# Batch 0 partly in split form, and batch 1's x requested ahead of a weight load, in a category-conditioned residual kernel

### Which function is being tuned?

```python
# x: (128, 128, 512) f32; ids: (128,) in 0..30; W: (32, 512, 512) f32; b: (32, 512) f32
out = x + einsum('bti,bio->bto', x, W[ids]) + b[ids][:, None, :]
```

### What does the change do?

Three things change. Batch 0's chunks 0 and 1 stay plain float32 (`RAW` = 2), and chunks 2 and 3 are computed as six float32r products into the same accumulation; ScalarE and VectorE therefore split only half of batch 0's x early. The other half, which only the general path for batch 0 reads, is split after batch 1's (`s_xb`). VectorE splits the weight chunks in the order 0, 2, 3, 1 (`LOW`), and batch 1 takes its chunks in that order. SyncE issues the first half of category 1's weights after batch 1's x, not before it.

```diff
--- before.py
+++ after.py
@@ -32,6 +32,8 @@
     LA = 2
     WS = KT * D
     W1 = ((0, 2), (2, KT))
+    RAW = 2
+    LOW = (0, 2, 3, 1)
 
     with ExitStack() as ctx:
         def sb(name, shape, dt):
@@ -97,6 +99,7 @@
         s_wh = sem("s_wh")
         s_w = sem("s_w")
         s_raw = sem("s_raw")
+        s_xb = sem("s_xb")
         s_xh = sem("s_xh")
         s_pt = sem("s_pt")
         s_xl = sem("s_xl")
@@ -163,7 +166,6 @@
             eng.load(first, low1[0:1, 0:1])
             x_load(eng, 0, bass.ds(eng.snap(first, min_val=0, max_val=C * B - 1) % B, 1))
             eng.dma_start(raw(0, 3, KT), W[0, :, 3 * D:]).then_inc(s_w0[2], 16)
-            w1_load(0)
             eng.wait_ge(s_tab, 1)
             ahead = table(eng, "la", tbc, B, 0, B - 1)
             behind = table(eng, "st", tbc, B, 0, B - 1)
@@ -172,13 +174,14 @@
             def load(i):
                 b = ahead(i)
                 if i == NX:
-                    eng.wait_ge(s_xl, 1)
+                    eng.wait_ge(s_xb, 2)
                     eng.wait_ge(s_mm, 2)
                 elif i > NX:
                     eng.wait_ge(s_pt, i - NX)
                 x_load(eng, i, bass.ds(b, 1))
 
             load(1)
+            w1_load(0)
             load(2)
             load(3)
             bias_load(eng, 0, 1, s_b0[0])
@@ -276,13 +279,17 @@
             eng.wait_ge(s_one, 3)
             eng.activation(spare[:, :], ones[:, 0:1], ACT.Copy)
 
+            def high_0(k0, k1, done):
+                eng.wait_ge(s_x[0], 16)
+                eng.activation(xh[:, 0, k0:k1, :], xs[:, 0, k0:k1, :], ACT.Copy).then_inc(done, 1)
+
             def high(i):
                 eng.wait_ge(s_x[i % NX], 16 * (i // NX + 1))
+                if i == NH:
+                    eng.wait_ge(s_xb, 2)
                 if i >= NH:
                     eng.wait_ge(s_mm, i - NH + 2)
                 eng.activation(xh[:, i % NH, :, :], xs[:, i % NX, :, :], ACT.Copy).then_inc(s_xh, 1)
-                if i == 0:
-                    return
                 if i >= NT:
                     eng.wait_ge(s_xl, i - NT + 1)
                 eng.activation(pT[i % NT][:, :, :], xs[:, i % NX, :, :], ACT.Copy).then_inc(s_pt, 1)
@@ -290,9 +297,11 @@
             for k in range(KT):
                 eng.wait_ge(s_ri, k + 1)
                 eng.activation(wh[:, chunk(0, k, k + 1)], raw(0, k, k + 1), ACT.Copy).then_inc(s_rh, 1)
-                if k == 1:
-                    high(0)
-            for i in range(1, B):
+                if k == RAW - 1:
+                    high_0(RAW, KT, s_xh)
+            high(1)
+            high_0(0, RAW, s_xb)
+            for i in range(2, B):
                 high(i)
         @block.vector
         def _(eng):
@@ -328,25 +337,28 @@
 
             def low(i):
                 eng.wait_ge(s_xh, i + 1)
-                if i == 0:
-                    eng.tensor_tensor(xl[:, 0, :, :], xs[:, 0, :, :], xh[:, 0, :, :].bitcast(f32),
-                                      ALU.subtract).then_inc(s_xl, 1)
-                    return
                 eng.wait_ge(s_pt, i)
                 eng.tensor_tensor(xl[:, i % NH, :, :], pT[i % NT][:, :, :], xh[:, i % NH, :, :].bitcast(f32),
                                   ALU.subtract).then_inc(s_xl, 1)
+
+            def low_0(k0, k1, done):
+                eng.tensor_tensor(xl[:, 0, k0:k1, :], xs[:, 0, k0:k1, :], xh[:, 0, k0:k1, :].bitcast(f32),
+                                  ALU.subtract).then_inc(done, 1)
 
             def low_w(k):
                 eng.wait_ge(s_rh, k + 1)
                 eng.tensor_tensor(wl[:, chunk(0, k, k + 1)], raw(0, k, k + 1), wh[:, chunk(0, k, k + 1)].bitcast(f32),
                                   ALU.subtract).then_inc(s_wd, 1)
 
-            low_w(0)
-            low_w(1)
-            low(0)
-            low_w(2)
-            low_w(3)
+            for k in LOW[:1]:
+                low_w(k)
+            eng.wait_ge(s_xh, 1)
+            low_0(RAW, KT, s_xl)
+            for k in LOW[1:]:
+                low_w(k)
             low(1)
+            eng.wait_ge(s_xb, 1)
+            low_0(0, RAW, s_xb)
             eng.wait_ge(s_tab, 1)
             eng.tensor_scalar(tv[:, :], tbc[:, :], 1.0, float(D), ALU.subtract, ALU.mult).then_inc(s_tab, 1)
             eng.wait_ge(s_bat, 2)
@@ -392,6 +404,7 @@
             warm(1, 256)
 
             HH, HL, LH = 0, 1, 2
+            first = [(p, k) for p in (HH, HL, LH) for k in LOW]
             early = [(p, k) for p in (HH, HL, LH) for k in range(KT)]
             plain = [(p, k) for p in (LH, HL, HH) for k in range(KT)]
             pair = {HH: (xh, wh), HL: (xh, wl), LH: (xl, wh)}
@@ -403,13 +416,15 @@
                 eng.wait_ge(s_xh, i + 1)
                 if i >= NA:
                     eng.wait_ge(s_fin, i - NA + 1)
+                if i == 0:
+                    eng.wait_ge(s_xb, 2)
                 for n, (p, k) in enumerate(order):
-                    if (p, k) == (LH, 0):
+                    if p == LH and order[n - 1][0] != LH:
                         eng.wait_ge(s_xl, i + 1)
                     if i == 1 and p == HH:
                         eng.wait_ge(s_rh, k + 1)
                     if i == 1 and p == HL:
-                        eng.wait_ge(s_wd, k + 1)
+                        eng.wait_ge(s_wd, LOW.index(k) + 1)
                     xp, wp = pair[p]
                     mm = eng.matmul(pA[i % NA][:, :], xp[:, i % NH, k, :], wp[:, bass.ds(at + k * D, D)],
                                     start=(n == 0), stop=(n == 3 * KT - 1))
@@ -417,10 +432,20 @@
 
             with eng.If_lt(lowest, B):
                 eng.wait_ge(s_x[0], 16)
-                for k in range(KT):
+                for k in range(RAW):
                     eng.wait_ge(s_ri, k + 1)
-                    mm = eng.matmul(pA[0][:, :], xs[:, 0, k, :], raw(0, k, k + 1),
-                                    start=(k == 0), stop=(k == KT - 1))
+                    eng.matmul(pA[0][:, :], xs[:, 0, k, :], raw(0, k, k + 1), start=(k == 0), stop=False)
+                eng.wait_ge(s_xh, 1)
+                for p, k in ((HH, 2), (LH, 2), (HH, 3), (LH, 3), (HL, 2), (HL, 3)):
+                    if p == HH:
+                        eng.wait_ge(s_rh, k + 1)
+                    if (p, k) == (LH, 2):
+                        eng.wait_ge(s_xl, 1)
+                    if p == HL:
+                        eng.wait_ge(s_wd, LOW.index(k) + 1)
+                    xp, wp = pair[p]
+                    mm = eng.matmul(pA[0][:, :], xp[:, 0, k, :], wp[:, chunk(0, k, k + 1)],
+                                    start=False, stop=(p, k) == (HL, 3))
                 mm.then_inc(s_mm, 1)
                 eng.wait_ge(s_tab, 1)
                 eng.matmul(pA[1][:, 0:1], fill[:, 0:128], fill[:, 0:1], start=True, stop=True).then_inc(s_raw, 1)
@@ -433,7 +458,7 @@
             eng.wait_ge(s_tab, 1)
             row(0)
             for i in range(1, B):
-                batch(i, row(i), early if i < 6 else plain)
+                batch(i, row(i), first if i == 1 else early if i < 6 else plain)
 
 
 def kernel(x, itok_B_0_30, L0_cond_W, L0_cond_b):
```

### What does the profiler show before the change?

How to read it: one execution, slowest core, us unless ns; L and a number is a source line. 1 busy time by engine, 2 the same in 40 slices (tenths; PEclk the granted TensorE clock), 3 DMA queues, 4 the chain that set the end, 5 groups by cost and what they waited for, 6 DMA issues and landing times.

```text
span 362.2 us, 6828 instructions
## 1 busy us (share of the span) xinstructions
PE 356.0 (98%) x1552; PEld 290.5 (80%) x1552; DVE 173.6 (48%) x277; ACT 146.5 (40%) x261; POOL 268.4 (74%) x147
## 2 busy tenths in 40 slices
PE   8899999999999999999999999999999999999996
PEld 3588888888888888888888888888888888888884
DVE  6745455445445445445445445444444544544542
ACT  4444244434434244434434434434434334434420
POOL 3887999897449598799973999799979899934000
PEclk9899999999999999999999999999999999999999
DMA  7999998999786998889998899989998999865532
GB/s 208 370 375 319 385 362 309 327 362 344 281 286 216 368 333 286 300 307 372 339 318 271 278 361 335 339 290 373 318 330 288 357 347 328 328 205 182 195 116 89
DMA packets 43381, 109.51 MB, mean 302 GB/s; under 512 B 4817, under 2 KB 4818, under 8 KB 38610
## 3 DMA queue, kind: packets, MB, share of 16 engines
q1 hardware_dynamic: 37730, 70.01, 54.4%
q0 software_dynamic: 5328, 38.28, 30.7%
q10 hardware_dynamic: 288, 0.79, 0.6%
HBM read 75.50 MB, written 33.55 MB: 301 GB/s over the span
## 4 chain that ended last, share of the span: by engine, by line
PE 98%; issue 1%; DVE 0%
PE pA L414 96%; PE pA L371 1%; PE pA L422 1%; DVE os L364 0%; PE pA L388 0%; DVE fill L306 0%; PE pS L381 0%; PE pS L380 0%; PE pS L390 0%; PE pA L426 0%
## 5 line engine op out<-in xcount | busy, mean ns | idle before, releaser
L364 DVE TENSOR_TENSOR os<-pA,bb 128x512 f32<-128x512 f32 x128 | 88.5, 691 | 177.4 <-PE pA L414 177.2
L283 ACT ACTIVATE xh<-xs 128x512 fp32r<-128x512 f32 x128 | 80.9, 632 | 198.6 <-PE pA L414 119.8
L262 POOL TENSOR_TENSOR wl<-wr,wh 128x2048 fp32r<-128x2048 f32 x30 | 138.7, 4622 | 2.5
L414 PE MATMUL pA<-wh,xh 128*128 x508 | 136.0, 390 | 1.8 <-issue 1.8
L414 PE MATMUL pA<-wl,xh 128*128 x508 | 136.5, 391 | 0.0
L414 PE MATMUL pA<-wh,xl 128*128 x508 | 136.4, 391 | 0.0
L414 PEld LDWEIGHTS pA<-wh,xh 128*128 128x128 f32 x508 | 95.6, 188 | 22.1 <-issue 2.3
L414 PEld LDWEIGHTS pA<-wh,xl 128*128 128x128 f32 x508 | 96.0, 189 | 20.0
L414 PEld LDWEIGHTS pA<-wl,xh 128*128 128x128 f32 x508 | 95.7, 188 | 20.0
L336 DVE TENSOR_TENSOR xl<-pT,xh 128x512 fp32r<-128x512 f32 x127 | 86.5, 681 | 5.7 <-ACT pT L288 5.6
L258 POOL TENSOR_SCALAR wh<-wr 128x2048 fp32r<-128x2048 f32 x30 | 57.5, 1917 | 40.8 <-PE pA L414 39.0
(11 more groups left out here) (43 smaller groups left out, 17.7 us busy)
## 6 DMA issues: line engine op xcount, KB each, us to landing
xs<-xt SPq DMA_DIRECT2D x128, 256.0 KB, 5.4
out<-os SPq DMA_DIRECT2D x128, 256.0 KB, 4.9
wr<-w POOLq DMA_DIRECT2D x29, 1024.0 KB, 7.5
bb<-bias POOLq DMA_DIRECT2D x7, 1024.0 KB, 9.4
wr<-w SPq DMA_DIRECT2D x2, 512.0 KB, 6.1
wr<-w SPq DMA_DIRECT2D x1, 1024.0 KB, 8.0
wr<-w ACTq DMA_DIRECT2D x1, 512.0 KB, 3.7
bb<-bias SPq DMA_DIRECT2D x2, 256.0 KB, 7.0
```

Source lines behind the costliest of these rows:

```text
L262: eng.tensor_tensor(wl[:, at], wr[:, c % NR, :], wh[:, at].bitcast(f32), ALU.subtract).then_inc(s_wp if c == 2 else s_w, 1)
L283: eng.activation(xh[:, i % NH, :, :], xs[:, i % NX, :, :], ACT.Copy).then_inc(s_xh, 1)
L364: eng.tensor_tensor(os[:, i % NO, :], pA[i % NA][:, :], bb[:, bass.ds(at, D)], ALU.add)._wait_ge(s_mm, i + 2).then_inc(s_fin, 1)
L414: mm = eng.matmul(pA[i % NA][:, :], xp[:, i % NH, k, :], wp[:, bass.ds(at + k * D, D)], start=(n == 0), stop=(n == 3 * KT - 1))
```

### What were the times without the change?

| | before |
|---|---|
| median of 3 runs | 362.85 us (362.52 to 364.73) |
| the profiled execution, its own time | 364.06 us |
| its span in the profile | 362.2 us |
| PE (matmul) busy | 356.0 us, 98% of the span |
| DVE / ACT / POOL busy | 173.6 / 146.5 / 268.4 us |
| HBM read and written over the span | 301 GB/s |
| chain that ended last | PE 98%, issue 1% |

### What was expected?

The prediction took the kernel to be bound by TensorE, with only the head able to give time back. An earlier start of batch 1 (1.5 us) plus the clock staying up (1.6 us) gave 3.1 us less: 359.8 us, range 358.8 to 361.7.

### Did it help?

Faster: a run takes 0.57% less time than it did.

| | before | after |
|---|---|---|
| median of 10 runs | 362.9 us (362.3 to 364.76) | 361.16 us (360.97 to 361.86) |
| the profiled execution, its own time | 364.06 us | 361.15 us |
| its span in the profile | 362.2 us | 359.3 us |
| mean granted clock over the span | 0.994 | 1.000 |

The ratio is 0.9943, with a 95% interval of 0.9922 to 0.9964: about 2 us less by means, 1.7 us by medians. The scatter says something too: some runs before lie near 364.5 us and the others near 362.6, while all runs after lie within 0.9 us.

A forecast was written before the change was run, and what follows sets the result against it.

The forecast's parts named there:

- X of batch 1 in at about 9.3 us, batch 1 starting near 10.1, 1.5 us saved.: Head: batch 1's x, loaded ahead of category 1's weights, lets batch 1 start near 10.1 instead of 11.58 us, saving 1.5 us.
- Replacing four plain float32 instructions by six float32r ones changes nothing while x is late.: Batch 0: 1.35 instead of 1.8 us of instructions, ending at about 9.4 us; no gain alone while batch 1's x is late.
- TensorE's pause between batch 0 and batch 1 shrinks from 1.8 to 0.7 us, the clock stays up, and this saves 1.6 us more.: Head: with the shorter pause the clock stays up, and batch 1 takes 2.7 instead of 4.31 us, saving 1.6 us.
- The later batches keep most of it; half is lost if x of batch 2 is late.: After batch 1: most of the 3.1 us stays; half is lost if batch 2's x is late or the clock falls.
- The delayed weights of categories 1 and 2 have time to spare.: Category 1's weights come about 1 us later, with slack until batch 6; otherwise stalls at batches 6 and 9, about 365 us.

### Why the direction and the range were right, and the size was not

The prediction was 359.8 us with a range of 358.8 to 361.7; measured were 361.16 us, inside the range but close to its upper end. It added two terms of about equal size, 1.5 us for an earlier start of batch 1 and 1.6 us for TensorE's clock. The main cause of the measured outcome is the first: batch 1's x is no longer queued behind 512 KB of weights. With this move alone the kernel took 361.51 us against 363.96 us without it. With the move undone and the rest of the change kept, batch 0's last two chunks as six float32r products, it took 364.88 us. (In these three kernels two waits are taken against constants in place of registers.)

- *X of batch 1 in at about 9.3 us, batch 1 starting near 10.1, 1.5 us saved.* Right, with a small slip: 9.3 plus the copy of 0.63 plus 0.3 us is 10.2, or 1.35 us saved. X was in at 9.04 and batch 1 started at 9.97, 1.6 us earlier than the 11.58 before. Between executions with the clock up, the medians fell from 362.62 us to 361.16 us, or 1.5 us. That this is just the term as it was put is partly luck: in the traces 1.6 us were won at the start, and about 0.4 us given back at batches 1, 2 and 9. The Trainium skill, "DMA: Bandwidth & Descriptors", section "Queues, rings and completion order", says that on each DMA engine the descriptors of one ring are consumed in the order in which they were put there. The trace agrees: a load of 256 KB issued at 6.4 us was ready 4.3 us later behind the weights, 2.66 us later ahead of them.
- *Replacing four plain float32 instructions by six float32r ones changes nothing while x is late.* Right in that it gains nothing, wrong in that it costs nothing. The split form alone took 364.88 us against 363.96 without it: batch 0 ends earlier, the pause gets longer, and the clock fell in 9 of 12 executions instead of 3 of 12. Next to the earlier load it is worth 0.2 us at most (361.64 against 361.86 us), less than the noise.
- *TensorE's pause between batch 0 and batch 1 shrinks from 1.8 to 0.7 us, the clock stays up, and this saves 1.6 us more.* This is the step that failed, by its size. The mechanism was right: the pause shrank to 0.4 us in the profile, no execution after showed a fallen clock, and eight matmuls on constant data put into the pause of the kernel before were enough to keep it up in 12 of 12. But the fall is not part of every execution of the kernel before. It came in 20 of 55 (mean clock 0.994 or 0.995). Where it came, the median was 364.64 instead of 362.62 us, so 2.0 us. Spread over all executions that is 0.36 x 2.0 = 0.7 us in the mean, and it moves the median of the 55 by only 0.2 us, to 362.84. Start and clock together, 1.5 + 0.7 = 2.2 us, agree with the ratio of 0.9943, which is 2.1 us of 363. The evidence lay in the profile before: the profiled execution took 364.06 us where the median was 362.85. A row taken from an execution 1.2 us above the median was charged in full to the median.
- *The later batches keep most of it; half is lost if x of batch 2 is late.* They kept it. X of batch 2 was late a little: batches 1 and 2 took 2.95 and 2.84 us, where the kernel before, in a profile with its clock up, took 2.84 and 2.72 us. The loss was 0.2 us and not half.
- *The delayed weights of categories 1 and 2 have time to spare.* Right for category 1. For category 2 the spare time is used up: its first batch started at 32.13 us, its first group of four matmuls took 1.01 instead of 0.91 us, and GpSimd went on from the wait that ends its preparation at 32.49 us, later than the 30.95 us before although TensorE was 2.9 us further on. What ended last there was not the split of the weights, done at 30.46 us, but a load of 512 KB of biases: GpSimd issued it at 21.86 us, 1.2 us later than before, and its wait for it ended near 31.95. This cost 0.15 us at most, without a fall of the clock, but the next such gain in the head would stall there.

The Trainium skill, "TensorE: Matmul & The Clock Gate", section "What's actually happening", says that the number of matmuls which run at the low clock at the start of a kernel differs from run to run. The traces agree, if a long weight load is taken as the sign of the low clock: in batch 0 none was longer than 190 ns in the kernel before, and in a trace with the earlier load alone three took 340 ns. The fall at batch 1 varies as well, in 20 of 55 executions of one program. Why one execution keeps its clock and the next does not is not shown by these runs. The length of the pause may be part of it: it was 1.80 us in the one trace with the fall, and 0.75 us in the trace of the kernel before with constants, which has none.

### What carries over to other kernels?

When a wait in the head ends with a load, look at what was issued ahead of that load on the same queue; moving the request of a bulk transfer behind it costs one line and here gave nearly all of the gain, while taking work off the engine that waits gave nothing by itself. Before a term is taken from a profile, set the profiled execution's own time beside the median: here a difference of 1.2 us was a fallen clock that most executions do not have. Such an event enters the sum with its frequency, and a change that removes the pause that invites it narrows the scatter more than it moves the median.

### What did the runs show of the hardware that was not expected?

**The pause before a fall.** In the kernel before, the clock fell in 20 of 55 executions, and TensorE paused 1.8 us in the one that was profiled; with the split form alone, whose pause is 0.7 us longer in the one pair of like profiles, it fell in 9 of 12; with the pause filled, or cut to 0.4 us or less as in the profiles of the whole change, in none of 12 and none of 22. The pauses of the other executions are not on record. In the profile of before the clock, on 1.00 through the pause, went to 0.50 about 1 us after the work had begun again at 11.58 us, and rose again near 16.2 us. Windows of the kernel before (PEclk, the granted clock, is the third number from the end):

```profile
12.40:12.60 0.20, 0.20 (x2) 0.17 (x1) 0.20 (x2) 0.20 (x1) 0.20 (x1) 1.00 0.80 318
12.60:12.80 0.20, 0.20 (x2) 0.19 (x1) 0.20 (x1) 0.20 (x2) 0.20 (x1) 0.85 1.09 440
15.50:15.90 0.40, 0.40 (x3) 0.31 (x2) 0.40 (x1) 0.40 (x1) 0.31 (x2) 0.50 1.01 430
...
16.10:16.30 0.20, 0.20 (x2) 0.17 (x2) 0.20 (x2) 0.20 (x1) 0.20 (x1) 0.86 1.06 451
```

**The start varies by a microsecond.** The category numbers, 512 bytes, landed at 2.0 us in four profiles, at 2.5 us in one and at 3.1 us in three, and everything behind them moved with them.

**The clock's record can miss a slow stretch.** In the profile of the earlier load alone (its own time 363.54 us, 2 us above its median) TensorE's weight loads during batch 0 took 340 ns up to 10 us and 190 ns from 11 us on:

```profile
8.93 0.34 PEld L424 LDWEIGHTS pA<-wr,xs 128*128 128x128 f32 x1 [0.52 <-issue]
9.79 0.34 PEld L424 LDWEIGHTS pA<-wr,xs 128*128 128x128 f32 x1 [0.52 <-issue]
10.64 0.23 PEld L424 LDWEIGHTS pA<-wr,xs 128*128 128x128 f32 x1 [0.52 <-issue]
11.11 0.19 PEld L424 LDWEIGHTS pA<-wr,xs 128*128 128x128 f32 x1 [0.24 <-issue]
```

while a window of the same stretch gives the clock as full:

```profile
8.60:9.40 0.80, 0.80 (x2) 0.34 (x1) 0.80 (x2) 0.63 (x1) 0.06 (x1) 1.00 0.97 292
```

The pitch of the matmuls was 0.85 instead of 0.43 us, twice as long, and batch 0 took 5.5 instead of 3.7 us. The Trainium skill, "TensorE: Matmul & The Clock Gate", section "Seeing it yourself", warns that the recorded clock events on trn2 have been unreliable and should be checked against another measure; this trace agrees, and the duration of one weight load is such a measure. With constants the kernel before has two such loads, up to 9.3 us, and a batch 0 of 5.00 us; its record says 1.00 as well. For the fall at batch 1 the record is borne out by the times: the executions with 0.994 or 0.995 took 2.0 us longer.
